# Sixteen shuffle DMAs of each step, issued by three engines instead of one

## The chip, the cores and the metric

The kernel runs on one core of one Trainium2 chip. The metric is the time of one execution on the device, in microseconds (us). A profiled execution gives a trace beside it, whose span runs from its first to its last instruction.

## The reference

The program scores a history of 50 items for each of 512 queries (width D = 256), in two ways, and mixes the results:

```python
act_in = concat([qe, history, qe - history, qe * history], -1)   # 512 x 50 x 1024
h = prelu(act_in @ W1.T + b1, a1); h = prelu(h @ W2.T + b2, a2)
scores = where(mask, (h @ W3.T + b3)[..., 0], -inf)
interest = einsum('bs,bsd->bd', softmax(scores), history)
q, k, v = query @ Wq.T + bq, history @ Wk.T + bk, history @ Wv.T + bv   # 4 heads of 64
mha = softmax(where(mask, q k / 8, -inf)) v;  mha = mha @ out_w.T + out_b
z = concat([interest, mha], -1) @ Wo.T + bo
y = prelu(layernorm(z) * ln_w + ln_b, ao)
```

Everything is float32, apart from the mask terms.

## The kernel before

The 512 queries are cut into 26 sets (`NS`) of 20 (the last has 12), and one step of a software pipeline handles one set at each of its stages. A set's history is 1 MB. It lies in `hist` with history rows on partitions, and the first layer needs it turned (`hT`, features on partitions). The turning is done in two moves. First DVE transposes 32x32 blocks, two instructions for a set (`flip_blocks`, L726: `flip<-hist`), which leaves each block in its own group of 32 partitions. Then 16 DMAs from SBUF to SBUF carry the blocks from partition group i to partition group j (`shuffle`, L234: `hT<-flip`, 64 KB each, 32 partitions by 512 elements). All 16 are issued by SyncE (SP), which also issues the loads of `hist` (`load`, L221).

Every engine has one program, written out by hand, and works through it in order; semaphores tie the engines together. There are six buffers of `hist`, two of `flip` and three of `hT`. For set n:

- SP: `shuffle(n)` waits for `flipped` (the transposes of set n) and for `layer2` of set n-3 (which frees `hT`). Behind it in the program stands `load(n+3)`, which waits for `pool_done` of set n-3, since that set still occupies the buffer of `hist`. Behind the load stands `shuffle(n+1)`.
- DVE, step n: `flip_blocks(n+2)`, then `times_query(n+1, 0)` (L735: `qhT<-hT,qn`, the first instruction that needs all 16 DMAs of set n+1), then `add_query(n)` (L743) and `prelu1(n)` (L750), the masking of set n-1 (L755), `times_query(n+1, 1)` and a reciprocal.
- PE, step n (all through a helper, L321): `first_layer(n)` on `hT` and `qhT`, `scores_of(n-1)`, `pool_rows(n-2)` (`psum<-hist,p_w`, signals `pool_done`), `logits_of(n)`, `second_layer(n)` (`psum<-h,w2T`, which waits for `prelu1(n)`), then two groups of transposes (L411, L386).
- ACT, step n: `spread_query(n+2)` (L628, eight copies that make `qn`), `take_pooled(n-2)` (L659, waits for `pool_done`), `take_exp(n-1)` (L647), `activate2(n)` (L640), copies of heads (L666, L669) and `place_p(n-1)` (L653).
- GpSimd (POOL): constants at the start, then for each of five blocks of sets one power (L313) and, for four of them, the store of the block's output (L316).

What a reader of `hT` waits for is one count of a semaphore of each of the three buffers:

```python
def wait_shuffled(engine, n):
    engine.wait_ge(shuffled[n % 3], 16 * K * K * (n // 3 + 1))
```

Of the kernel before, what the change touches and what calls it, by code (L numbers as in the profile page):

```python
# [20 lines left out]
def at_least(engine, semaphore, count):  # L21

    if count <= 0:
        return
    engine.wait_ge(semaphore, count)


def rec_kernel(nc, mask, query, history, w1_t, wq_t, wk, wv_t, out_w, wo_t, columns, rows, out):
# [10 lines left out]
    J = 2  # L39
# [3 lines left out]
    T = 32  # L43
    K = P // T
    NF = B // (G * E)
    NS = NF + 1
    GB = G * E
# [4 lines left out]
    BLOCKS = ((0, 6), (6, 12), (12, 18), (18, 22), (22, NS))  # L52
    NB = len(BLOCKS) - 1
# [3 lines left out]
    WARM_UP = 24  # L57
    STAY_WARM = 5
    LOGITS, FIRST, SECOND, SOFT, HEADS = 0, 2, 4, 6, 7
    KQ_BANKS = ((0, 1), (7, 5), (4, 3), (0, 1))  # L60
# [7 lines left out]
    with ExitStack() as ctx:  # L68
# [3 lines left out]
        def sem(name):  # L72
            return ctx.enter_context(nc.semaphore(name))
# [3 lines left out]
        flip = sb("flip", [P, 2, K, SLOTS])  # L77
        hT = sb("hT", [P, 3, K, C, J, G, T])
# [74 lines left out]
        y = w1_n[:, 0:2, :, :].rearrange("p f c a -> p (f c a)")  # L153
# [40 lines left out]
        flipped, qn_ready, qhT_ready = sem("flipped"), sem("qn_ready"), sem("qhT_ready")  # L194
        shuffled = [sem(f"shuffled{k}") for k in range(3)]
        layer1, h1_sum, h1_ready = sem("layer1"), sem("h1_sum"), sem("h1_ready")
        layer2, h2_ready = sem("layer2"), sem("h2_ready")
# [9 lines left out]
        stored, last_stored = sem("stored"), sem("last_stored")  # L207
# [3 lines left out]
        def wait_shuffled(engine, n):  # L211

            engine.wait_ge(shuffled[n % 3], 16 * K * K * (n // 3 + 1))

        @block.sync
        def _(sp):
# [10 lines left out]

            def shuffle(n):

                sp.wait_ge(flipped, J * (n + 1))  # L230
                at_least(sp, layer2, n - 2)
                for j in range(K):
                    for i in range(K):
                        sp.dma_start(hT[j * T:(j + 1) * T, n % 3, i, :, :, :, :].rearrange("p c j g t -> p (c j g t)"),  # L234
                                     flip[i * T:(i + 1) * T, n % 2, j, :]).then_inc(shuffled[n % 3], 16)

            for r in range(2):
# [3 lines left out]
            load_weight(wk_n[:, :, :], wk, ld_wk)  # L241
            load(1)
            shuffle(0)
            load(2)
            shuffle(1)
            load(3)
            shuffle(2)
            load_weight(outw_n[:, :, :], out_w, ld_late)
# [4 lines left out]
            for n in range(3, NS):  # L253
                shuffle(n)
                if n + RING - 3 < NS:
                    load(n + RING - 3)
# [8 lines left out]
        def _(pool):  # L265
# [43 lines left out]

            for t in range(NB + 1):  # L310
                side = slice(0, (BLOCKS[t][1] - BLOCKS[t][0]) * GB if t < NB else R_LAST)
                pool.wait_ge(z_moments, 2 * t + 2)
                pool.tensor_tensor(rstd[side, 1:2], rstd[side, 0:1], minus_half[side, :], ALU.pow).then_inc(z_rstd, 1)  # L313
                if t < NB:
                    pool.wait_ge(y_ready, t + 1)
                    pool.dma_start(out[BLOCKS[t][0] * GB:BLOCKS[t][1] * GB, :], y[side, :]).then_inc(stored, 16)  # L316

# [263 lines left out]
        def _(act):  # L581
# [97 lines left out]
            def step(n):  # L679
                here = lambda back: 0 <= n - back < NS  # L680
                if here(-2):
                    spread_query(n + 2)
                if n == 0:
                    keep_rows()
# [19 lines left out]
            act.wait_ge(cleared, 8)  # L704
            spread_query(0)
            act.wait_ge(signs, 4)
            keep_q(0)
            keep_q(1)
            keep_heads(0)
            keep_heads(1)  # L710
            spread_query(1)
            keep_heads(2)
            keep_heads(3)
# [275 lines left out]
```

## Time and profile before

| | us |
|---|---|
| median of 3 runs | 354.58 |
| lowest and highest of them | 350.36, 355.36 |
| the profiled execution, its own time | 352.96 |
| span of its trace | 350.9 |
| DVE busy / PE busy / ACT busy / POOL busy in the span | 190.8 / 268.3 / 123.8 / 13.9 |

A run takes some 2 us more than the span of its trace. An engine's busy time leaves out waits and the issuing of DMAs: a program of SP, which only issues, counts as never busy, and has rows of its own in the trace (SPq, as POOLq and ACTq are the issuing of the other two).

### The profile page before, as it was taken

The page shows a single profiled execution, that of the slowest core. Times are in us where ns is not written, and L with a number is a line of the kernel's source. Part 1 is how long each engine was busy: PE and PEld are TensorE (multiplying, and loading weights), DVE is VectorE, ACT ScalarE, POOL GpSimd, SP SyncE. Part 2 cuts the span into 40 slices and gives each one's busy share as a digit, 9 for nine tenths or more (in the row PEclk, how much of TensorE's full clock was granted, in tenths as well). Part 3 has the DMA queues.
Part 4 walks back from the last instruction along what each step waited for, and adds up shares of the span by engine and source line. Part 5 has one row for each costly group of instructions (what it writes and reads, how often), then busy time and mean ns, then how long its engine had stood idle before and what let it go on. Part 6 is the DMA issues. An engine that isn't in the chain of part 4 may idle for free.

```text
span 350.9 us, 5501 instructions
## 1 busy us (share of the span) xinstructions
PE 268.3 (76%) x1956; PEld 114.3 (33%) x1956; DVE 190.8 (54%) x321; ACT 123.8 (35%) x417; POOL 13.9 (4%) x42
## 2 busy tenths in 40 slices
PE   5776748597884987876949795992993995779984
PEld 5522212243232333322313252341330442224342
DVE  1886542771674556637724765663555557551722
ACT  4243222433441453334404432440450543333250
POOL 8100000000000000000000000000000000000000
PEclk9899858699897898996987999698797898999998
DMA  8857889756776677578666775665577377443000
GB/s 228 272 144 165 219 274 261 197 153 118 213 201 176 114 212 216 142 168 221 180 149 169 204 214 150 166 179 165 137 196 205 82 217 169 112 104 86 0 11 8
DMA packets 37744, 57.88 MB, mean 165 GB/s; under 512 B 9000, under 2 KB 11136, under 8 KB 37718
## 3 DMA queue, kind: packets, MB, share of 16 engines
q1 hardware_dynamic: 35727, 56.29, 60.6%
q0 software_dynamic: 272, 0.84, 0.8%
q10 hardware_dynamic: 1718, 0.41, 0.6%
q8 instruction: 15, 0.25, 0.3%
q14 instruction: 12, 0.09, 0.1%
HBM read 29.72 MB, written 0.52 MB: 86 GB/s over the span
## 4 chain that ended last, share of the span: by engine, by line
SPq 49%; PE 24%; DMA 9%; DVE 9%; issue 8%; POOLq 0%; ACT 0%; POOL 0%; DVEq 0%; ACTq 0%
SPq L234 46%; PE psum L321 22%; DMA hT<-flip 7%; DVE qhT L735 3%; DMA hist<-in_history_dram 2%; DVE h L750 2%; SPq L221 2%; DVE h L743 2%; PE psum L411 2%; PE psum L386 1%; SPq L226 1%; DVE flip L726 1%; DVE query_n L880 0%; DVE w_n L886 0%; DVE w_n L884 0%
## 5 line engine op out<-in xcount | busy, mean ns | idle before, releaser
L735 DVE TENSOR_TENSOR qhT<-hT,qn 128x1024 f32<-128x1024 f32 x52 | 63.4, 1222 | 123.8 <-DMA hT<-flip 123.8
L321 PE MATMUL psum<-h,w2T 64*128 64x500 f32 (+1 forms) x104 | 37.8, 812 | 68.3 <-DVE h L750 68.3
L726 DVE STREAM_TRANSPOSE flip<-hist 128x1024 f32<-128x1024 f32 x52 | 61.3, 1217 | 14.0 <-DMA hist<-in_history_dram 11.2
L321 PE MATMUL psum<-hT,w1T 128*64 128x512 f32 x208 | 60.5, 710 | 2.2 <-DMA hT<-flip 2.2
L321 PE MATMUL psum<-qhT,w1T 128*64 128x512 f32 x208 | 49.3, 595 | 0.0
L647 ACT ACTIVATE log_p<-log_t,small 128x250 f32<-128x250 f32 (+1 forms) x26 | 13.0, 500 | 96.5 <-DVE small L755 96.5
L628 ACT COPY qn<-qT 128x200 f32<-128x200 f32 (+1 forms) x205 | 43.4, 318 | 5.3 <-DVE qhT L735 5.2
L640 ACT ACTIVATE h<-psum,b_s,side_of 128x1000 f32<-128x1000 f32 (+1 forms) x26 | 30.7, 1180 | 24.6 <-PE psum L321 24.6
L659 ACT ACTIVATE pooled<-psum,small 128x256 f32<-128x256 f32 x26 | 12.3, 473 | 65.4 <-PE psum L321 65.4
L321 PEld LDWEIGHTS psum<-h,w2T 64*128 64x128 f32 x104 | 9.6, 225 | 76.1 <-DVE h L750 75.1
L321 PE MATMUL psum<-hist,p_w 125*32 125x256 f32 (+1 forms) x416 | 27.4, 380 | 0.5 <-ACT p_w L653 0.5
L321 PE MATMUL psum<-hT,kq 128*32 128x256 f32 x416 | 27.3, 379 | 0.0
L321 PEld LDWEIGHTS psum<-qhT,w1T 128*64 128x64 f32 x208 | 15.2, 141 | 31.8 <-issue 30.3
L321 PEld LDWEIGHTS psum<-hT,w1T 128*64 128x64 f32 x208 | 15.0, 165 | 28.4 <-issue 22.9
L750 DVE SCALAR_TENSOR_TENSOR h<-h,columns_c 128x500 f32<-128x500 f32 (+1 forms) x26 | 19.1, 733 | 0.9
L743 DVE TENSOR_TENSOR h<-psum,u 128x500 f32<-128x500 f32 (+1 forms) x26 | 17.3, 664 | 2.4 <-PE psum L321 2.4
L321 PEld LDWEIGHTS psum<-hT,kq 128*32 128x32 f32 x416 | 13.4, 109 | 9.6 <-issue 0.8
L321 PEld LDWEIGHTS psum<-hist,p_w 125*32 125x32 f32 (+1 forms) x416 | 12.8, 109 | 9.5 <-ACT p_w L653 1.1
L321 PE MATMUL psum<-h,w_x 128*32 128x250 f32 x200 | 15.7, 385 | 0.0
L313 POOL TENSOR_TENSOR rstd<-rstd,minus_half 120x1 f32<-120x1 f32 (+2 forms) x5 | 3.4, 679 | 292.3 <-DVE rstd L873 292.3
L411 PEld LDWEIGHTS psum<-ident,pooled 128*128 128x128 f32 x52 | 6.1, 164 | 24.7 <-issue 24.2
L411 PE MATMUL psum<-ident,pooled 128*128 128x128 f32 x52 | 13.8, 356 | 0.0
(139 smaller groups left out, 210.8 us busy)
## 6 DMA issues: line engine op xcount, KB each, us to landing
hT<-flip SPq DMA_DIRECT2D x416, 64.0 KB, 2.9
hist<-in_history_dram SPq DMA_DIRECT2D x25, 1024.0 KB, 6.3
hist<-in_history_dram SPq DMA_DIRECT2D x1, 600.0 KB, 5.8
query_n<-in_query_dram SPq DMA_DIRECT2D x2, 256.0 KB, 4.1
woT<-in_wo_t_dram SPq DMA_DIRECT2D x1, 512.0 KB, 4.2
rows_b<-in_rows_dram POOLq DMA_DIRECT2D x1, 384.0 KB, 6.7
out_dram<-w_n POOLq DMA_DIRECT2D x3, 120.0 KB, 2.5
w_n<-in_w_t_dram ACTq DMA_DIRECT2D x1, 256.0 KB, 5.2
```

Of the source, the lines that this page charges most:

```text
L221: sp.dma_start(hist[0:parts, n % RING, :, :, :].rearrange("p g j d -> p g (j d)"), bass.AP(base.tensor, base.offset, [[J * D, parts], [ste ...
L234: sp.dma_start(hT[j * T:(j + 1) * T, n % 3, i, :, :, :, :].rearrange("p c j g t -> p (c j g t)"), flip[i * T:(i + 1) * T, n % 2, j, :]).th ...
L321: return pe.matmul(o, l, r, start=first, stop=last, skip_group_check=True)
L411: ins = pe.transpose(bank[HEADS][:, c * P:(c + 1) * P], pooled[:, c * P:(c + 1) * P], ident[:, :])
L628: ins = act.copy(view(qn, ((n % 2) * C * K + i) * G * T + r0 - i * T, [(K * G * T, C), (T, G), (1, r1 - r0)]), view(qT, n * GB + e, [(B, C ...
L640: act.activation(view(h2, 0, [(P, G * J), (1, w)]), bank_view(SECOND, 0, [(512, J), (P, G), (1, w)]), ACT.Relu, bias=b2_s[:, :], scale=sid ...
L647: act.activation(log_p[:, 0:w], log_t[:, 0:w], ACT.Exp, bias=small[:, n % 2:n % 2 + 1], scale=-1.0, accum_out=small[:, 2 + n % 2:3 + n % 2 ...
L659: act.activation(pooled[:, :], bank[SOFT][:, D:2 * D], ACT.Copy, scale=small[:, 4 + n % 2:5 + n % 2]).then_inc(pooled_kept, 1)
L726: dve.transpose(view(flip, (n % 2) * K * SLOTS + j * G * T, [(J * G * T, C), (SLOTS, K), (1, G * T)]), view(hist, (n % RING) * G * J * D + ...
L735: dve.tensor_tensor(view(qhT, (n % 2) * K * SLOTS + c * J * G * T, dims), view(hT, (n % 3) * K * SLOTS + c * J * G * T, dims), view(qn, (( ...
L743: dve.tensor_tensor(view(h1, 0, [(P, G), (SJ, e), (1, SJ)]), bank_view(FIRST + n % 2, 0, [(P, G), (SJ, e), (1, SJ)]), view(u, n * GB, [(e, ...
L750: dve.scalar_tensor_tensor(valid, valid, a1_c[:, :], valid, ALU.mult, ALU.max).then_inc(h1_ready, 1)
```

## The change

The 16 DMAs of a set are the same transfers in the same numbering, x = 0 to 15, with i = x % 4 the source group and j = x // 4 the destination group. SP now issues x = 0 to 8, ScalarE (ACT) x = 9 to 11 and GpSimd x = 12 to 15. The first two count on `shuffled`, GpSimd's on semaphores of their own, `shuffled_p`; every reader waits for both. In ACT's program the three stand behind `spread_query` of the same set; GpSimd's four stand in a loop over the steps, in which the powers and stores of the blocks are placed between them. Each of the three engines waits by itself for `flipped` and `layer2`.

```diff
+    FROM_SP, FROM_ACT = 9, 12
...
+        shuffled_p = [sem(f"shuffled_p{k}") for k in range(3)]
...
-            engine.wait_ge(shuffled[n % 3], 16 * K * K * (n // 3 + 1))
+            engine.wait_ge(shuffled[n % 3], 16 * FROM_ACT * (n // 3 + 1))
+            engine.wait_ge(shuffled_p[n % 3], 16 * (K * K - FROM_ACT) * (n // 3 + 1))
+
+        def shuffle(engine, n, first, last, landed):
+
+            engine.wait_ge(flipped, J * (n + 1))
+            at_least(engine, layer2, n - 2)
+            for x in range(first, last):
+                i, j = x % K, x // K
+                engine.dma_start(hT[j * T:(j + 1) * T, n % 3, i, :, :, :, :].rearrange("p c j g t -> p (c j g t)"),
+                                 flip[i * T:(i + 1) * T, n % 2, j, :]).then_inc(landed[n % 3], 16)
...
             for n in range(3, NS):
-                shuffle(n)
+                shuffle(sp, n, 0, FROM_SP, shuffled)
                 if n + RING - 3 < NS:
                     load(n + RING - 3)
...
+            for n in range(-2, NS + 1):
+                if n + 2 < NS:
+                    shuffle(pool, n + 2, FROM_ACT, K * K, shuffled_p)
+                for t in range(NB):
+                    if n == BLOCKS[t][1] + 2:
+                        root(t)
+                    if n == min(BLOCKS[t][1] + 3, NS):
+                        pool.wait_ge(y_ready, t + 1)
...
                 if here(-2):
                     spread_query(n + 2)
+                    shuffle(act, n + 2, FROM_SP, FROM_ACT, shuffled)
```

SP's program from the last weight load on, before, where L226 is a weight load, L221 a load of `hist` and L234 a shuffle DMA:

```order
L226 DMA wvT<-in_wv_t_dram 128x2x256
L221 DMA hist<-in_history_dram 128x4x512 x2
L234 DMA hT<-flip 32x512 [waits layer2,flipped]
L234 DMA hT<-flip 32x512 x15
L221 DMA hist<-in_history_dram 128x4x512 [waits pool_done]
```

The same place now:

```order
L238 DMA wvT<-in_wv_t_dram 128x2x256
L233 DMA hist<-in_history_dram 128x4x512 x2
L224 DMA hT<-flip 32x512 [waits layer2,flipped]
L224 DMA hT<-flip 32x512 x8
L233 DMA hist<-in_history_dram 128x4x512 [waits pool_done]
```

Seven DMAs of each set have left SP, and the load with its wait for `pool_done` stands where it stood, between the shuffles of two sets.

ACT's program in the middle of a step before, from the last copies of `spread_query` on:

```order
L628 COPY qn<-qT 128x2x4x11
L628 COPY qn<-qT 128x2x4x21
L628 COPY qn<-qT 128x2x4x4
L628 COPY qn<-qT 128x2x4x25
L659 ACTIVATE pooled<-psum,small 128x256 [waits recips,pool_done]
L647 ACTIVATE log_p,small<-log_t,small 128x250 [waits p_turned,masked]
L640 ACTIVATE h<-psum,b_s,side_of 128x8x125 [waits scores,layer2]
```

The same place now:

```order
L640 COPY qn<-qT 128x2x4x11
L640 COPY qn<-qT 128x2x4x21
L640 COPY qn<-qT 128x2x4x4
L640 COPY qn<-qT 128x2x4x25
L224 DMA hT<-flip 32x512 [waits layer2,flipped]
L224 DMA hT<-flip 32x512 x2
L671 ACTIVATE pooled<-psum,small 128x256 [waits recips,pool_done]
L659 ACTIVATE log_p,small<-log_t,small 128x250 [waits p_turned,masked]
```

Three DMAs and their wait have come between the spreading and `take_pooled`.

POOL's program behind its last constants, before:

```order
L305 DMA rows_b<-in_rows_dram 128x768
L307 MEMSET minus_half 128x1
L313 TENSOR_TENSOR rstd<-rstd,minus_half 120x1 [waits z_moments,half_made]
L316 DMA out_dram<-w_n 120x256 [waits y_ready]
L313 TENSOR_TENSOR rstd<-rstd,minus_half 120x1 [waits z_moments]
```

And now, around the power and the store of the first block:

```order
L224 DMA hT<-flip 32x512 [waits layer2,flipped]
L224 DMA hT<-flip 32x512 x3
L316 TENSOR_TENSOR rstd<-rstd,minus_half 120x1 [waits z_moments]
L224 DMA hT<-flip 32x512 [waits layer2,flipped]
L224 DMA hT<-flip 32x512 x3
L326 DMA out_dram<-w_n 120x256 [waits y_ready]
```

POOL, which had nothing between two blocks, now issues four DMAs for each set, with power and store in between.

## Rows read from the trace of the kernel before

**Rows 1.** The page, part 4: the chain that ended last, by line.
```profile
SPq L234 46%; PE psum L321 22%; DMA hT<-flip 7%; DVE qhT L735 3%; DMA hist<-in_history_dram 2%; DVE h L750 2%; SPq L221 2%; DVE h L743 2%; PE psum L411 2%; PE psum L386 1%; SPq L226 1%; DVE flip L726 1%; DVE query_n L880 0%; DVE w_n L886 0%; DVE w_n L884 0%
```

**Rows 2.** Waits of the engines: us in total, times, longest us.
```profile
DVE qhT L735 <- DMA hT<-flip: 123.8, 26, 8.7
...
PE psum L321 <- DVE h L750: 68.3, 22, 6.7
```

**Rows 3.** Waits of SP, same columns.
```profile
SPq L221 <- PE psum L321: 23.9, 11, 3.7
```

**Rows 4.** The line of the shuffle DMAs: issue in ns, issue to landing in us.
```profile
L234 SPq DMA_DIRECT2D hT<-flip x416: 507/591/1608, 12.3 to 322.4; - x139
...
DMA to landing us min/median/max: 1.9/2.9/8.6
```

**Rows 5.** Timeline of SP: start us, us, what.
```profile
180.76 10.03 SPq L234 DMA_DIRECT2D hT<-flip  x16
193.07 0.37 SPq L221 DMA_DIRECT2D hist<-in_history_dram  x1
193.55 0.51 SPq L234 DMA_DIRECT2D hT<-flip  x1
```

**Rows 6.** The chain in order of time, behind the last of those 16.
```profile
190.20 3.05 DMA hT<-flip
...
193.38 1.23 DVE qhT L735
...
196.03 1.10 PE psum L321 x3
```

**Rows 7.** Timeline of PE, from one second layer to the last matmul before the next.
```profile
171.16 1.11 PE L321 MATMUL psum<-h,w2T 64*128 64x500 f32 x4 [0.75 <-DVE h L750]
...
176.82 1.05 PE L321 MATMUL psum<-hist,p_w 125*32 125x256 f32 x16
...
178.78 0.27 PE L321 MATMUL psum<-same_b,not_row 5*128 5x250 bf16 x1
```

**Rows 8.** Timeline of PE, a second layer late in the run, behind idle time.
```profile
315.86 1.11 PE L321 MATMUL psum<-h,w2T 64*128 64x500 f32 x4 [2.27 <-DVE h L750]
```

**Rows 9.** Windows: stretch, length, busy us, granted clock (PEclk), DMA share, GB/s.
```profile
180.00:190.80 10.80, 6.54 (x22) 2.56 (x24) 6.37 (x9) 3.90 (x14) 0.00 (x0) 0.68 0.80 194
133.40:139.40 6.00, 3.75 (x16) 1.87 (x14) 5.07 (x12) 1.56 (x3) 0.00 (x0) 0.84 0.86 261
305.00:316.00 11.00, 8.03 (x68) 3.26 (x70) 7.21 (x11) 3.75 (x12) 0.00 (x0) 1.00 0.42 103
```

**Rows 10.** Timeline of PE, second layers of step 1 and step 25.
```profile
48.87 1.20 PE L321 MATMUL psum<-h,w2T 64*128 64x500 f32 x2 [6.56 <-DVE h L750]
...
334.94 0.78 PE L321 MATMUL psum<-h,w2T 64*128 64x300 f32 x4
```

**Rows 11.** Timeline of DVE in one step: first product, and the transposes behind the second.
```profile
181.61 1.22 DVE L735 TENSOR_TENSOR qhT<-hT,qn 128x1024 f32<-128x1024 f32 x1 [6.70 <-DMA hT<-flip]
...
185.67 2.35 DVE L726 STREAM_TRANSPOSE flip<-hist 128x1024 f32<-128x1024 f32 x2
```

**Rows 12.** Timeline of ACT in the step of rows 7.
```profile
173.92 1.70 ACT L628 COPY qn<-qT 128x200 f32<-128x200 f32 x8
177.93 0.47 ACT L659 ACTIVATE pooled<-psum,small 128x256 f32<-128x256 f32 x1 [2.32 <-PE psum L321]
```

**Rows 13.** The line of POOL's stores: issue in ns, issue to landing in us.
```profile
L316 POOL DMA_DIRECT2D out_dram<-w_n x4: 568/574/582, 150.6 to 336.7; - x4
...
DMA to landing us min/median/max: 2.0/2.4/3.6
```

**Rows 14.** Timeline of DVE and POOL around the first of these stores.
```profile
150.21 2.36 DVE L726 STREAM_TRANSPOSE flip<-hist 128x1024 f32<-128x1024 f32 x2
...
150.60 0.57 POOL L316 DMA_DIRECT2D out_dram<-w_n  x1 [10.37 <-DVE w_n L886]
```

**Rows 15.** The page: all that the DMA engines moved.
```profile
DMA packets 37744, 57.88 MB, mean 165 GB/s; under 512 B 9000, under 2 KB 11136, under 8 KB 37718
```

More of the change, by code:

```diff
@@ L226, in load_weight @@
                 sp.dma_start(dst, src.rearrange("(t p) d -> p t d", p=P)).then_inc(signal, 16)
[L228 to L235, printed above, removed]
             for r in range(2):
@@ L242, in _ @@
             load(1)
-            shuffle(0)
+            shuffle(sp, 0, 0, FROM_SP, shuffled)
             load(2)
-            shuffle(1)
+            shuffle(sp, 1, 0, FROM_SP, shuffled)
             load(3)
-            shuffle(2)
+            shuffle(sp, 2, 0, FROM_SP, shuffled)
             load_weight(outw_n[:, :, :], out_w, ld_late)
@@ L308, in _, with root @@
             pool.wait_ge(half_made, 1)
-            for t in range(NB + 1):
+            def root(t):
                 side = slice(0, (BLOCKS[t][1] - BLOCKS[t][0]) * GB if t < NB else R_LAST)
@@ L313, in _ @@
                 pool.tensor_tensor(rstd[side, 1:2], rstd[side, 0:1], minus_half[side, :], ALU.pow).then_inc(z_rstd, 1)
-                if t < NB:
-                    pool.wait_ge(y_ready, t + 1)
-                    pool.dma_start(out[BLOCKS[t][0] * GB:BLOCKS[t][1] * GB, :], y[side, :]).then_inc(stored, 16)
+            for n in range(-2, NS + 1):
[6 more added lines that the diff above has]
+                        pool.wait_ge(y_ready, t + 1)
+                        pool.dma_start(out[BLOCKS[t][0] * GB:BLOCKS[t][1] * GB, :],
+                                       y[0:(BLOCKS[t][1] - BLOCKS[t][0]) * GB, :]).then_inc(stored, 16)
+            root(NB)
         @block.tensor
@@ L705, in _ @@
             spread_query(0)
+            shuffle(act, 0, FROM_SP, FROM_ACT, shuffled)
             act.wait_ge(signs, 4)
@@ L711, in _ @@
             spread_query(1)
+            shuffle(act, 1, FROM_SP, FROM_ACT, shuffled)
             keep_heads(2)
```

## The prediction

> **What bounds the kernel now.** I read the chain that ended last first: nearly half of the span is SyncE issuing shuffle DMAs, its next entry is TensorE with 22% [rows 1]. Then the waits: VectorE's first product of a step stands 123.8 us for shuffle DMAs, and TensorE in turn 68.3 us for VectorE [rows 2]. So the step is set by how fast SP gets 16 DMAs out. One issue takes 591 ns [rows 4]; the last of a group begins 190.20 - 180.76 = 9.44 us after the first [rows 5, 6], so the pace is 9.44/15 = 0.63 us.
>
> SP is not the limit all the time: 11 times its load waits, 23.9 us in all, for TensorE [rows 3], and the next set's shuffles stand behind that load. This closes a loop over two steps, which I add up from rows at the full clock:
> - pool_rows ends at 176.82 + 1.05 = 177.87, or 6.71 us after the second layer began [rows 7]
> - load issued 0.05 us later, first shuffle 193.55 - 193.07 = 0.48 us behind it [rows 5]
> - last shuffle 9.44 us behind the first
> - its landing 3.05 us, and 0.13 us to the product [rows 6]
> - product to second layer 196.03 - 193.38 = 2.65 us [rows 6]
>
> The sum is 22.5 us, or 11.26 a step. The trace has (334.94 - 48.87)/24 = 11.92 us [rows 10]; the rest I put to the clock, which stood at 0.68 where TensorE had waited long [rows 9], and to steps that end a block.
>
> **What changes in the loop.** Seven of 16 DMAs leave SP: the last of nine begins 8 x 0.63 = 5.04 us after the first. That removes 4.4 us from the loop: 18.1 us, 9.06 a step. The load with its wait stays in front, so I expect the loop to stay the bound, with SP now waiting longer for TensorE. What else could be late:
>
> - TensorE by itself needs 178.78 + 0.27 - 171.16 = 7.9 us a step [rows 7]. It would idle 1.2 to 1.5 us in each; a second layer behind 2.27 us of idle time still took 1.11 us [rows 8], in a stretch with clock 1.00 [rows 9]. So the slow stretches should go (at 0.68, about midway between the levels of 1.2 and 2.4 GHz, the stretch is a mixture).
> - ACT's three. In a step counted from the second layer, the spreading ends at 173.92 + 1.70 - 171.16 = 4.46 us [rows 12]; the transposes of the set end, counted by the product with 2.65 us to the second layer, at 185.67 + 2.35 - 184.26 = 3.76 us [rows 11]. So the added wait is over before ACT reaches it. Behind it three issues of 0.63 end at about 6.4 us. Queued behind them are take_pooled, which starts at 6.77 us [rows 12] since it waits for TensorE, then the exponential and the second activation. Price zero; the cover is 0.4 us. At SP's slowest issue, 1.6 us [rows 4], they end at 9.3 us; take_pooled then comes 2.5 us late, and the transposes behind the second layer catch some of it: at most 1 us a step.
> - POOL's four. They wait for the same transposes (3.76 us) and must have landed when SP's last does, at 6.71 + 0.05 + 0.48 + 5.04 + 3.05 = 15.3 us. That leaves 11.5 us for four, and a POOL DMA took 0.57 us to issue and 2.4 to land [rows 13]: 4 x 0.57 + 2.4 = 4.7 us if they overlap. Free up to 2.3 us for each. Between blocks POOL's power and store wait for results of the end of a step and are done before the next transposes.
> - The second semaphore adds one wait to readers; the gap of 0.13 us before the product [rows 6] bounds its price, nothing to 0.1 us a step; I take 0.05.
> - DMA traffic. SP's nine now sit within 5 us behind a 1 MB load on the same queue, while today the last of 16 goes out 10 us behind it. I add 0.15 us a step for a landing nearer 3.4 than 3.05 us; the bounds are 1.9 and 8.6 us [rows 4].
> - Steps that end a block have more work on TensorE, which less idle time can absorb: 0.15 us a step.
>
> That makes 9.06 + 0.35 = 9.4 us a step.
>
> Here a rule speaks against the change. The row first: a POOL DMA issued while DVE's transposes ran took its usual 0.57 us [rows 14], so nothing here shows DVE holding POOL up. The Trainium skill (SBUF — State Buffer, "A bandwidth-pool intuition that's wrong") has a GpSimd DMA of about 620 ns take about 3100 ns beside a DVE copy, since both want one port pair; four of these would be an estimated 12.4 us a step, and the run about 359 us by that page. For the transposes the row contradicts it; beside the loop's products and sums no row shown has a POOL DMA, so I keep it as a second cause of the POOL rival below, with a share of its chance.
>
> **The start.** Up to the second layer of step 1 (48.87 us [rows 10]) SP issues three groups; 3 x 7 x 0.63 = 13.2 us less. Part of it is taken by loads of hist and by DVE's and ACT's preparations, which don't move: I take 7.5, bounds 4 and 13.
>
> **The sum.** 48.87 - 7.5 = 41.4 us; 24 steps of 9.4 are 225.6; the tail behind the last second layer, 350.9 - 334.94 = 16 us, is bound by other engines and stays. Span 283.0 us. The profiled run took 2.1 us more than its span: 285.1 us. It was 1.6 us below the median, so on that scale 286.6 us. For other paces the time is 61.0 + 24 x pace.
>
> **The rivals.**
> - *TensorE becomes the bound.* If SP's issues and landings run at their fastest (507 ns and 1.9 us [rows 4]), the loop is 0.05 + 0.48 + 8 x 0.51 + 1.9 + 0.13 + 2.65 + 6.71 = 16.0 us, 8.0 a step, about TensorE's own 7.9; with block ends 8.3: 260 us. For it: less waiting keeps the clock up. Against: 591 ns is the median of 416.
> - *The DMA engines become the bound.* 57.88 MB [rows 15] over 26 steps is 2.23 MB a step. In the densest stretch they moved 261 GB/s at a share of 0.86, in another 194 at 0.80 [rows 9]; filled up, 303 and 242 GB/s, so 7.3 to 9.2 us a step. By the second, shuffles behind the load would land late; midway between median and largest landing (5.7 us) the loop is 20.8 us, 10.4 a step: 311 us. Against: of nine DMAs on SP eight write the first two partition groups, the other seven the other two and go out earlier, so traffic is spread more evenly than now.
> - *POOL works its DMAs off one at a time* (the other side). The trace has no two POOL DMAs close together, so it doesn't show whether they overlap. If each holds POOL until it has landed, 0.57 + 2.4 = 3.0 us [rows 13], four are 11.9 us a step: no gain, 347 to 355 us. With the 2.9 us that shuffles need [rows 4], 3.5 each and 14 us a step, the three groups at the start cost 42 us where they now take 32, and the time is near 400 us. Being held for each DMA by the DVE instruction that runs, at most 1.2 us [rows 11], would make it 0.57 + 1.2 = 1.8 us, which still hides. POOL begins to bind at 2.35 us for a DMA and decides the sign at 2.98. Against: issue and landing are separate rows for POOL as for SP, whose issues plainly don't wait for landings.
> - *ACT is held up.* With the 1 us a step from above: 311 us at worst.
> - *The change doesn't do what it says:* it moves the DMAs, but the load's wait takes the place of the issue time. This is partly in my forecast: without that wait the step would be nearer TensorE's 7.9.
>
> On the general rule, the rows say that issuing is the largest share of the chain [rows 1]. The Trainium skill (DMA: Bandwidth & Descriptors, "Issuing engines are not separate DMA queues") says that issuing from several engines saves only issue time, usually small beside the transfer. The first half agrees with the trace; the second does not, at 0.59 us of issue for each of 416 DMAs.
>
> **How the numbers follow.** Forecast, the SP loop at 8.9 to 9.9 us a step (275 to 299 us): 0.62. TensorE bound (255 to 275): 0.12. DMA bound or ACT held up (299 to 320): 0.17. POOL one at a time or held up: 0.07, of which 0.02 without a gain and 0.05 slower. Something not thought of, slower: 0.02. The range of 8 in 10 takes the forecast, most of the second and of the third: 262 to 316 us. About 2% is what a measurement of this kernel can tell from no change; faster by more has 0.90, within 0.03, slower 0.07.
>
> **What would show it.** Right: SP's rows have nine shuffles to a load and the load waits in nearly every step, some 2 to 3 us each, well above 23.9 us in all; DVE's wait for shuffles falls from 123.8 us to about 60; PE's mean clock rises above 0.95; ACT's take_pooled still waits for TensorE and not for its queue. Wrong: POOL issues of over 2.3 us, or landings of its DMAs that end DVE's wait; shuffle landings with a median above 4 us; ACT's chain (pooled, exponential) releasing TensorE. The forecast fails if the loop through SP's load is not what sets the pace behind the change.

## The result and the profile after

The changed kernel took 320.16 us in the median of four runs (318.91 to 322.11), the kernel before 353.88 us beside it: a ratio of 0.9065, 95% interval 0.898 to 0.915. The direction was right and the size was not: 286.6 us was forecast, and the time lies 4.2 us above the range. The profiled execution took 320.02 us, its span is 318.0 us, where the sum gave 283.0. A ratio leaves out runs over 1.5% longer than the shortest of their kernel, and none is given where too few are left or they lie too far apart.

The lines of the changed kernel: a shuffle is issued in L224, a load in L233; the first product is L750, the transposes L741, most of TensorE L333; the end of the program L69.

The chain that ended last, by engine and by line, answers to [rows 1]:

```profile
PE 34%; SPq 24%; DMA 21%; DVE 12%; issue 6%; DVEq 0%; POOLq 0%; ACT 0%; POOL 0%; ACTq 0%
PE psum L333 30%; SPq L224 21%; DMA hT<-flip 17%; DVE qhT L750 5%; DMA hist<-in_history_dram 4%; DVE h L765 3%; DVE h L758 2%; PE psum L423 2%; SPq L233 2%; DVE flip L741 1%; PE psum L398 1%; SPq L238 1%; DVE query_n L895 0%; DVE w_n L901 0%; DVE w_n L899 0%
```

SP's issuing has fallen from nearly half of the chain to 21%. What took its place is not TensorE alone: the flight of shuffle DMAs now has 17%.

Waits of DVE, PE, ACT and SP (us in total, times, longest), which answer to [rows 2, 3]:

```profile
DVE qhT L750 <- DMA hT<-flip: 70.6, 16, 7.9
PE psum L333 <- DVE h L765: 36.7, 11, 6.8
ACT pooled L671 <- PE psum L333: 59.2, 24, 4.8
SPq L233 <- PE psum L333: 83.9, 20, 9.3
SPq L69 <- PEq L69: 5.8, 1, 5.8
```

VectorE's wait for shuffles came down from 123.8 to 70.6 us. SP's wait in front of its loads rose from 23.9 us to 83.9 us, and it now comes at every one of the loop's 20 loads: the wait took over part of what the issue time gave up. PE's wait is 11 long ones of 3.3 us in the mean, not a short one in every step.

The line of the shuffles (issue in ns), and the page's DMA issues (KB each, median us to landing), which answer to [rows 4]:

```profile
L224 SPq DMA_DIRECT2D hT<-flip x234: 507/591/1702, 12.4 to 276.3; - x117
L224 POOL DMA_DIRECT2D hT<-flip x104: 496/498/569, 13.0 to 273.0; - x104
L224 ACTq DMA_DIRECT2D hT<-flip x78: 514/614/1332, 12.4 to 272.7; - x78
...
hT<-flip SPq DMA_DIRECT2D x234, 64.0 KB, 4.4
hT<-flip POOLq DMA_DIRECT2D x104, 64.0 KB, 3.4
hT<-flip ACTq DMA_DIRECT2D x78, 64.0 KB, 3.8
```

The issue costs are as expected on all three engines. The landing is not: the median of SP's shuffles was 2.9 us before and is 4.4 us now. What counts for the chain is the last shuffle of a group, and there the difference is larger: in the chain of the kernel before its flight has a median of 2.0 us (10 entries from second layer 1 on; the 3.05 us of [rows 6] is the longest of them behind step 4), in the chain of the changed kernel 4.6 us (11 entries).

One turn of the two-step loop, from the chain in order of time (start us, us, what), answers to [rows 6]:

```profile
140.97 2.04 PE psum L333 x4
...
144.06 6.61 PE psum L333 x40
...
150.68 0.37 SPq L233
...
151.15 0.51 SPq L224
...
156.16 4.73 DMA hT<-flip
...
161.08 1.23 DVE qhT L750
...
163.73 1.58 PE psum L333 x3
```

This turn of 22.8 us is one of the two longest behind step 4; the mean is 20.7 (two steps of 10.37).

And the windows: stretch and length, then the busy us of PE, of its weight loads, of DVE, ACT and POOL, then granted clock, DMA share and GB/s. The first four are of this turn, the next three of the whole run cut at the second layers of steps 1, 4 and 25 [rows 9, 10], and the last is of the kernel before, around the last shuffle of rows 6:

```profile
150.10:151.60 1.50, 1.50 (x30) 0.66 (x22) 1.50 (x4) 0.91 (x3) 0.00 (x0) 1.00 0.04 11
151.60:154.00 2.40, 2.40 (x14) 1.11 (x14) 2.40 (x4) 1.17 (x3) 0.00 (x0) 1.00 0.84 242
154.00:156.50 2.50, 2.50 (x16) 0.72 (x10) 0.51 (x1) 2.20 (x12) 1.70 (x4) 1.00 1.05 316
156.50:159.00 2.50, 2.50 (x44) 1.19 (x40) 0.00 (x0) 0.47 (x1) 0.27 (x1) 1.00 1.07 254
...
42.06:78.57 36.51, 28.89 (x210) 12.15 (x209) 19.38 (x29) 13.33 (x44) 5.88 (x12) 0.86 0.80 220
78.57:296.44 217.87, 188.69 (x1482) 77.80 (x1483) 137.25 (x216) 90.31 (x306) 42.09 (x83) 0.94 0.67 180
296.44:318.00 21.56, 9.91 (x108) 5.82 (x106) 4.22 (x14) 4.32 (x15) 1.13 (x2) 0.84 0.03 8
...
189.00:192.00 3.00, 3.00 (x26) 0.88 (x24) 0.00 (x0) 0.65 (x4) 0.00 (x0) 1.00 0.44 107
```

While SP waits, the DMA engines are nearly empty (share 0.04). Then a load of 1 MB and 1 MB of shuffles, SP's nine of one set and the other engines' seven of the next, start within 5.6 us and fill them (1.05, 1.07). The last shuffle is issued inside that burst and takes 4.73 us.

The cuts divide the miss of 35.0 us of span by the terms of the sum:

- start, 42.06 us against 41.4: 0.7 us
- three steps from second layer 1 to 4, 36.51 us against 3 x 9.4 = 28.2: 8.3 us
- 21 steps from 4 to 25, 217.87 us (10.37 each) against 197.4: 20.5 us
- tail, 21.56 us against 16.0: 5.6 us

The tail is one row, the last of the changed kernel against the kernel before (ns, then start us):

```profile
L69 POOLq DRAIN x1: 9594/9594/9594, 308.2 to 308.2; - x1
```

In the kernel before:

```profile
L68 POOLq DRAIN x1: 1106/1106/1106, 346.7 to 346.7; - x1
```

GpSimd's closing instruction ends at 317.8 us, when the last DMA issue of SP, at 310.24 us, is long past; SP stood 5.8 us at the end (the fifth wait above). That row names TensorE's queue (PEq), but SP's closing instruction comes at 317.9 us, right behind the drain, and in the runs below this wait follows the length of the drain.

### The profile page after: what moved, and what is told of

It reads as the page before. It is cut to its first block, busy times and chain, and to the rows that moved or that the text cites. A ratio compares the mean times of both kernels' runs of the same rounds, so it can differ in the third digit from the quotient of the medians.

```text
span 318.0 us, 5599 instructions
## 1 busy us (share of the span) xinstructions
PE 261.8 (82%) x1956; PEld 113.5 (36%) x1956; DVE 190.7 (60%) x321; ACT 123.1 (39%) x417; POOL 65.2 (21%) x146
## 4 chain that ended last, share of the span: by engine, by line
PE 34%; SPq 24%; DMA 21%; DVE 12%; issue 6%; DVEq 0%; POOLq 0%; ACT 0%; POOL 0%; ACTq 0%
PE psum L333 30%; SPq L224 21%; DMA hT<-flip 17%; DVE qhT L750 5%; DMA hist<-in_history_dram 4%; DVE h L765 3%; DVE h L758 2%; PE psum L423 2%; SPq L233 2%; DVE flip L741 1%; PE psum L398 1%; SPq L238 1%; DVE query_n L895 0%; DVE w_n L901 0%; DVE w_n L899 0%
## 5 line engine op out<-in xcount | busy, mean ns | idle before, releaser
L750 DVE TENSOR_TENSOR qhT<-hT,qn 128x1024 f32<-128x1024 f32 x52 | 63.1, 1216 | 72.6 <-DMA hT<-flip 70.6
L224 POOL DMA_DIRECT2D hT<-flip x104 | 51.4, 500 | 168.3 <-DVE flip L741 160.4
L741 DVE STREAM_TRANSPOSE flip<-hist 128x1024 f32<-128x1024 f32 x52 | 61.3, 1215 | 9.0 <-DMA hist<-in_history_dram 9.0
L333 PE MATMUL psum<-h,w2T 64*128 64x500 f32 (+1 forms) x104 | 33.7, 729 | 36.8 <-DVE h L765 36.7
L333 PE MATMUL psum<-hT,w1T 128*64 128x512 f32 x208 | 58.5, 689 | 0.0
L333 PE MATMUL psum<-qhT,w1T 128*64 128x512 f32 x208 | 49.0, 592 | 0.0
L671 ACT ACTIVATE pooled<-psum,small 128x256 f32<-128x256 f32 x26 | 12.3, 474 | 68.3 <-PE psum L333 59.2
L333 PE MATMUL psum<-hT,kq 128*32 128x256 f32 x416 | 28.2, 389 | 2.8 <-issue 2.8
L758 DVE TENSOR_TENSOR h<-psum,u 128x500 f32<-128x500 f32 (+1 forms) x26 | 17.3, 665 | 18.4 <-PE psum L333 18.4
L333 PE MATMUL psum<-hist,p_w 125*32 125x256 f32 (+1 forms) x416 | 27.4, 380 | 0.5 <-ACT p_w L665 0.5
L333 PEld LDWEIGHTS psum<-qhT,w1T 128*64 128x64 f32 x208 | 15.0, 139 | 31.3 <-issue 30.5
L333 PEld LDWEIGHTS psum<-h,w2T 64*128 64x128 f32 x104 | 8.8, 208 | 44.1 <-DVE h L765 41.5
L333 PEld LDWEIGHTS psum<-hT,w1T 128*64 128x64 f32 x208 | 14.6, 158 | 25.1 <-issue 23.1
L333 PEld LDWEIGHTS psum<-hT,kq 128*32 128x32 f32 x416 | 13.6, 111 | 12.7 <-issue 4.0
L333 PEld LDWEIGHTS psum<-hist,p_w 125*32 125x32 f32 (+1 forms) x416 | 12.8, 109 | 9.5 <-ACT p_w L665 1.1
L333 PE MATMUL psum<-h,w_x 128*32 128x250 f32 x200 | 15.7, 385 | 0.0
```

The source lines that it names most:

```text
L224: engine.dma_start(hT[j * T:(j + 1) * T, n % 3, i, :, :, :, :].rearrange("p c j g t -> p (c j g t)"), flip[i * T:(i + 1) * T, n % 2, j, :] ...
L333: return pe.matmul(o, l, r, start=first, stop=last, skip_group_check=True)
L671: act.activation(pooled[:, :], bank[SOFT][:, D:2 * D], ACT.Copy, scale=small[:, 4 + n % 2:5 + n % 2]).then_inc(pooled_kept, 1)
L741: dve.transpose(view(flip, (n % 2) * K * SLOTS + j * G * T, [(J * G * T, C), (SLOTS, K), (1, G * T)]), view(hist, (n % RING) * G * J * D + ...
L750: dve.tensor_tensor(view(qhT, (n % 2) * K * SLOTS + c * J * G * T, dims), view(hT, (n % 3) * K * SLOTS + c * J * G * T, dims), view(qn, (( ...
L758: dve.tensor_tensor(view(h1, 0, [(P, G), (SJ, e), (1, SJ)]), bank_view(FIRST + n % 2, 0, [(P, G), (SJ, e), (1, SJ)]), view(u, n * GB, [(e, ...
```

## The experiments

Times are medians of four runs; the kernel before took 353.46 us beside e1 to e4, 352.76 beside e5 to e8, 355.13 beside e9 to e11 and 355.21 beside e12. The number of a step is that of its set, and a pace is taken from second layer to second layer.

**e1_load_behind: is it SP's load with its wait?** Each load goes one place back, behind the next set's shuffles.

```diff
-            for n in range(4, RING):
+            for n in range(4, RING - 1):
                 load(n)
             for n in range(3, NS):
                 shuffle(sp, n, 0, FROM_SP, shuffled)
-                if n + RING - 3 < NS:
-                    load(n + RING - 3)
+                if n + RING - 4 < NS:
+                    load(n + RING - 4)
```

> The changed kernel with each load of hist moved one place back in SP's program, behind the shuffles of the next set, so that neither its wait for pool_done nor its 1 MB stands in front of them. Theory 1 (the two-step loop through SP's load still sets the pace; its shuffles land late because they stand behind the load's bytes in the same queue): the loop is gone, TensorE's own 7.9 us plus block ends bounds the step, 8.3 to 8.8 us, SP's wait for TensorE nearly gone, time 265 to 285 us. Rival (all DMA traffic together is what makes landings late, wherever the load stands): the step stays above 10 us, 305 to 325 us.

284.6 us (283.63 to 285.99), ratio to before 0.809 (0.803 to 0.815). SP's wait before loads is gone from the list, and it waits for the transposes instead; DVE's wait for shuffles falls to 26.1 us. The stretch from second layer 4 to 25 (us as in the windows above):

```profile
SPq L224 <- DVE flip L741: 42.0, 19, 8.2
...
DVE qhT L750 <- DMA hT<-flip: 26.1, 16, 4.9
...
73.58:260.62 187.04, 179.58 (x1483) 74.81 (x1482) 137.72 (x214) 89.46 (x304) 42.10 (x83) 0.98 0.76 209
```

TensorE is busy for 179.58 of 187.04 us: it has become the bound; many steps take 7.82 us from second layer to second layer, and the mean is 8.91. The landings stayed late (medians of 3.8 us for SP's shuffles, 4.9 for GpSimd's, 5.2 for ScalarE's), so what is gone is the loop and not the traffic. So the loop that the prediction put at the centre is the right one, and it held back some 31 of 218 us.

**e2_bytes_behind: the wait or the bytes?** The wait stays ahead of SP's shuffles, the load's DMA goes behind them.

```diff
             for n in range(3, NS):
+                at_least(sp, pool_done, min(n - 3, NS - RING))
                 shuffle(sp, n, 0, FROM_SP, shuffled)
-                if n + RING - 3 < NS:
-                    load(n + RING - 3)
+                if n + RING - 4 < NS and n > 3:
+                    load(n + RING - 4)
```

> The changed kernel with the wait for pool_done left in front of the shuffles, but the load itself, its bytes, behind them. Theory 1: the loop stays closed through the wait, but the last shuffle lands some 3.1 us after its issue and not 4.6, which gives 9.5 to 10 us a step and 295 to 310 us. Rival (total traffic): landings stay at 4.4 us in the median for SP's shuffles and the time at 320 us.

307.6 us; the profiled run was the shortest at 300.06 us, the three others took 307.4 to 307.9, and no ratio was to be had. In the profiled run SP's shuffles land in 3.4 us, the value that the prediction took, and 21 steps take 198.75 us, 9.46 each, against 9.4 in the prediction:

```profile
hT<-flip SPq DMA_DIRECT2D x234, 64.0 KB, 3.4
...
77.69:276.44 198.75, 180.21 (x1483) 74.60 (x1483) 138.35 (x214) 89.92 (x304) 42.10 (x83) 0.98 0.76 199
```

If all of the other runs' 7.6 us falls there, they have 9.8 a step. Either way the bytes ahead of the shuffles are worth 13 to 20 us, and the wait itself another 15 to 23 (e1).

**e3_before_load_behind: the same edit to the kernel before.** The diff is that of e1, with the load one place back behind sixteen shuffles.

> The kernel before, all 16 DMAs on SP, with only the load moved one place back. Theory 1 says that the loop through the load cost it 11.9 us a step where SP's own work is 16 x 0.63 + 0.6 = 10.7 us: some 24 us less, about 328 us, and SP never waits for TensorE. Rival (issue time is all there is): no gain, 350 us or more.

334.68 us, ratio 0.950 (0.943 to 0.958), a gain of 18.8 us of the 24 that were expected. With sixteen issues on SP the loop's wait is worth 18.8 us; with nine it is worth 35.6 (e1 against the changed kernel). Here the issue itself remains: SP has 69% of the chain.

**e6_pool_only and e7_act_only: one part of the change each.** SP 12 and GpSimd 4, and SP 13 and ScalarE 3, with the waits fitted to the counts.

```diff
-    FROM_SP, FROM_ACT = 9, 12
+    FROM_SP, FROM_ACT = 12, 12
...
```

```diff
-    FROM_SP, FROM_ACT = 9, 12
+    FROM_SP, FROM_ACT = 13, 16
...
```

> Only GpSimd's four moved: SP 12, ACT none, GpSimd four, the load in front as in the changed kernel. Issue theory (each DMA off SP takes 0.63 us out of the two-step loop): 4 x 0.63 / 2 x 24 = 30 us, and 5 at the start, less 5.6 us of drain at the end: 324 to 328 us. Queue theory (once fewer are issued, the last one lands later because the load is still in front of it, so the first ones taken away bring most): 318 to 323 us, with SP's landings still near 3 us.

> Only ACT's three moved: SP 13, ACT three, GpSimd none and no semaphores for it. Issue theory: 3 x 0.63 / 2 x 24 = 23 us and 4 at the start: 325 to 330 us, drain 1.1 us. Queue theory: 318 to 324 us. If ACT's issuing held up its other work: 335 us or more.

e6 took 327.31 us, ratio 0.928 (0.921 to 0.935), e7 324.35 us, ratio 0.919 (0.911 to 0.927): e6 lies in the range of the issue theory, e7 between the two theories. Either part alone has most of the gain. From second layer 1 to 25 the steps were 11.92 us before, 10.98 with three DMAs off SP, 10.85 with four, 10.60 with seven; the prediction's 0.63 us for each DMA, halved since the loop has two steps, would have made 10.97, 10.66 and 9.71. Three are worth their issue time in full, the next four less than a third of it (0.38 of 1.26 us). The landing of SP's shuffles is what grows instead. Its median over all of them is 2.9 us before, then in e7, e6 and the changed kernel 3.5, 3.7 and 4.4 (the lines below); the median of the last ones alone, by the chains, goes from 2.0 to 2.4, 2.9 and 4.6, so most of the growth at the place that counts comes with the last three or four that leave SP:

```profile
hT<-flip SPq DMA_DIRECT2D x338, 64.0 KB, 3.5
```

```profile
hT<-flip SPq DMA_DIRECT2D x312, 64.0 KB, 3.7
```

**e4_keep_warm and e8_keep_warm_aside: how much is the clock?** Twenty transposes, whose results nobody reads, fill TensorE's wait before the second layer: in e4 in every even step from step 2 on, in e8 from step 6 on and not in steps 8, 14, 20 and 24, which end a block. The diff is that of e8; the wait that it moves up makes sure that the bank which the transposes write is free.

```diff
+                at_least(pe, h2_ready, n)
+                if n % 2 == 0 and n > 4 and n not in [k1 + 2 for _, k1 in BLOCKS]:
+                    stay_warm(20, bank[SECOND])
                 pe.wait_ge(h1_ready, n + 1)
-                at_least(pe, h2_ready, n)
```

> The changed kernel with 20 idle transposes on TensorE in every second step, in front of the second layer's wait, where it stands idle 4 to 7 us. Theory (part of what was missing is the clock: idle time comes bunched in every second step, and the work behind it runs at half clock, 2.9 us for a pair of steps): second layers all take 1.11 us, clock above 0.97, 300 to 312 us. Rival (the slow stretches lie beside the loop, or the added work delays it): 318 us or more.

> The changed kernel with the 20 idle transposes only in those second steps that end no block, from step 6 on (in the run with all of them they had delayed the second layers of steps 8, 14, 20 and 24, which do not wait). Theory (bunched idle time lets the clock fall, and that costs some 1.6 us for each pair of steps it happens in): 305 to 313 us. Rival (clock beside the point): 317 to 322 us.

e4 took 318.98 us (314.8 to 325.71, no ratio): a miss. The block steps have little wait to fill (in the changed kernel 2.41, 1.27 and 1.34 us in steps 8, 14 and 20, none in step 24). In e4's trace the steps that lead to 14, 20 and 24 took 0.8, 0.8 and 2.2 us longer than there, and that ate a good part of what the others gained. e8 took 310.43 us (305.99 to 312.3), ratio to before 0.880 (0.873 to 0.887), so some 10 us less than the changed kernel. From second layer 4 on the granted clock was 1.00, with no edit to SP or its DMAs:

```profile
79.07:282.49 203.42, 190.84 (x1602) 86.75 (x1602) 137.12 (x216) 90.69 (x306) 41.95 (x83) 1.00 0.73 193
```

**e12_load_by_gpsimd: why do the shuffles land late?** GpSimd issues loads 6 and later, on semaphores of their own, behind its shuffles of that step; SP keeps the wait of e2.

```diff
...
+                at_least(sp, pool_done, min(n - 3, NS - RING))
                 shuffle(sp, n, 0, FROM_SP, shuffled)
-                if n + RING - 3 < NS:
-                    load(n + RING - 3)
...
                     shuffle(pool, n + 2, FROM_ACT, K * K, shuffled_p)
+                if RING <= n + 4 < NS:
+                    load(pool, n + 4)
```

> The changed kernel with each load from the seventh on issued by GpSimd, in a queue of its own, at the moment at which SyncE issued it; SyncE keeps its wait for the pooled rows ahead of its nine shuffles, and GpSimd issues its four shuffles of that step ahead of the load. What is asked is why SyncE's shuffles land 4.4 us after their issue (median) where they landed 2.9 us after it before. Theory A: load and shuffles, 2 MB, now start together after SyncE's wait and fill the 16 DMA engines (a DMA share of 1.02 to 1.10 from the load to the last landing, after 0.04 during the wait); then it doesn't matter whose queue the load stands in, SyncE's shuffles still land in 4.0 to 4.7 us, the steps from the fourth on take 10.1 to 10.5 us and the time is 314 to 323 us (less some 0.6 us a step if the load's own issue was on the path). Rival B: a shuffle waits for the load ahead of it in its own queue; then SyncE's shuffles land in 2.9 to 3.4 us, as where the load's bytes were moved behind them, the steps take 9.5 us and the time is 298 to 305 us.

329.49 us, ratio to before 0.930 (0.921 to 0.938): 9 us longer than the changed kernel, outside both theories' times, of which 1.5 us is a longer drain. The reading asked for is clear. SP's shuffles still land in 4.8 us although no load stands in their queue, and the DMA engines fill as before:

```profile
hT<-flip SPq DMA_DIRECT2D x234, 64.0 KB, 4.8
...
150.50:152.00 1.50, 1.50 (x30) 0.88 (x32) 1.23 (x2) 0.00 (x0) 0.00 (x0) 1.00 0.00 0
...
157.00:159.50 2.50, 2.50 (x28) 0.96 (x28) 0.00 (x0) 0.68 (x4) 1.27 (x3) 1.00 1.04 288
159.50:162.50 3.00, 1.62 (x26) 0.63 (x18) 0.00 (x0) 0.47 (x1) 0.79 (x1) 1.00 1.15 211
```

So it is not the order in SP's queue that makes them late; what is left is the sharing of the DMA engines, which are full while they fly. Of the 9.8 us by which the profiled span is longer, 6.7 lie in the 21 steps from 4 to 25 (224.53 us against 217.87), where the last shuffles land still later than in the changed kernel (a median of 5.6 us in the chain against 4.6); the reason is open.

**e5_half_pool: the share on GpSimd.** e1 with ten, four and two.

```diff
-    FROM_SP, FROM_ACT = 9, 12
+    FROM_SP, FROM_ACT = 10, 14
...
```

> The changed kernel with the load behind the shuffles, and GpSimd issuing two of 16 (SP ten, ACT four). Theory (GpSimd's last instruction, a drain, took 9.6 us in the changed kernel after 109 DMAs on its queue and 1.1 us in the kernel before after 5: it grows with the number of DMAs issued there, some 0.08 us for each, and ends the run): with 57 DMAs the drain takes about 5.4 us, the end behind the last second layer shrinks from 21.6 to 17 to 17.5 us, 279 to 283 us. Rival (the drain has a fixed price once GpSimd issues in the loop): 9.6 us again, 284 to 286 us.

283.7 us (280.15 to 288.98), ratio 0.797 (0.788 to 0.805). Against e1's 0.809 (0.803 to 0.815) the intervals overlap, so no difference is shown in the time. In the profile the drain is 5.3 us, and the tail 17.3 us against 21.6:

```profile
L69 POOLq DRAIN x1: 5349/5349/5349, 272.6 to 272.6; - x1
```

**e9_weights_behind: the first steps.** The changed kernel, with the three late weights, 1 MB, behind the fourth shuffle.

```diff
-            load_weight(outw_n[:, :, :], out_w, ld_late)
-            load_weight(woT[:, :, :], wo_t, ld_late)
-            load_weight(wvT[:, :, :], wv_t, ld_late)
...
                 shuffle(sp, n, 0, FROM_SP, shuffled)
+                if n == 3:
+                    load_weight(outw_n[:, :, :], out_w, ld_late)
+                    load_weight(woT[:, :, :], wo_t, ld_late)
+                    load_weight(wvT[:, :, :], wv_t, ld_late)
```

> The changed kernel with the three late weight loads (1 MB together) issued behind the fourth shuffle, not ahead of loads 4 and 5. The forecast was 8.3 us short in the first four steps (42.06 to 78.57, 36.5 us against four of 9.4). Theory A: part of that is the wait of the fifth reordering for load 4, which queues behind the weights (4.02 us in the changed kernel's trace); it falls under 1 us, the four steps take 32.5 to 34 us, and the time is 315.5 to 318.5 us. Rival B: the start is held by the shuffles and by second layers at half the clock, and the weights' bytes only take another's place: the four steps still take 36 us or more and the time is 319 to 321 us.

(From second layer 1 to 4 there are three steps, not the four that this text says.) 320.87 us, runs from 314.22 to 321.37, no ratio. Cuts at second layers 1, 4 and 25:

```profile
42.01:75.35 33.34, 29.46 (x209) 12.24 (x208) 19.48 (x30) 13.81 (x46) 5.90 (x12) 0.90 0.89 218
75.35:297.35 222.00, 190.94 (x1483) 78.22 (x1482) 137.31 (x214) 89.70 (x304) 42.09 (x83) 0.92 0.67 178
```

In this run, of 320.88 us, the three steps took 33.34 us, as theory A had it, so the weights did hold them up by 3.2 us. But the other 21 took 4.1 us more, at a lower clock (0.92 against 0.94), and why is open. The median agrees with rival B, though not for the reason that B gives. One run was shorter than both ranges, 314.22 us, and has no profile; so whether moving the weights alone gains anything is not shown.

**e10_all_three and e11_no_gpsimd: what the experiments point to.** Load one place back (e1), weights behind (e9), and ten, five and one; in e11 eleven, five and none.

```diff
-    FROM_SP, FROM_ACT = 9, 12
+    FROM_SP, FROM_ACT = 10, 15
...
```

```diff
-    FROM_SP, FROM_ACT = 9, 12
+    FROM_SP, FROM_ACT = 11, 16
...
```

> Load one place back, late weights behind the fourth shuffle, and SyncE with ten, ScalarE with five and GpSimd with one of the sixteen shuffles. Theory: GpSimd's final drain is 1.10 us plus 0.0816 us for each of 26 shuffles, 3.2 us, which ends ahead of the rest, so the tail is 16.0 us as where GpSimd issues none; second layers 9.0 us apart from 40.3 us on; span 272 us, time 270 to 278 us. Rival: ScalarE's five issues (some 3 us a step) come late, since they stand behind its copies of the queries; then the wait for shuffles is back over 40 us and the time is 283 to 295 us.

> As the run before it, with eleven shuffles on SyncE, five on ScalarE and none on GpSimd. Theory: the drain is 1.10 us as in the kernel before; SyncE needs 11 times 0.59 and a load, 7.1 us a step, still under the 7.82 us of a step that TensorE bounds; the tail is 16.0 us and the time within 2 us of the run with one shuffle on GpSimd, 270 to 280 us. Rival: one issue more on SyncE a step shows in full, since a step is still set by the last shuffle of SyncE: 0.59 us times 26 is 15 us more, 285 to 293 us.

e10 took 274.24 us (273.9 to 281.78), ratio 0.773 (0.765 to 0.780), inside its 270 to 278, and beats both kernels. DVE's wait for shuffles is 23.8 us, so the rival's 40 did not come, though ScalarE's five issues are no longer off the path: they have 7% of the chain. Its granted clock is 1.00 from second layer 1 on, TensorE never pauses in the first three steps, and the tail is 15.96 us, as before the change:

```profile
44.01:70.29 26.28, 26.28 (x209) 11.31 (x208) 19.73 (x30) 12.84 (x43) 1.49 (x3) 1.00 0.92 270
70.29:256.74 186.45, 178.63 (x1483) 73.77 (x1483) 138.62 (x214) 88.93 (x307) 14.19 (x26) 1.00 0.74 212
256.74:272.70 15.96, 9.91 (x108) 5.82 (x106) 4.21 (x14) 4.32 (x15) 1.14 (x2) 1.00 0.04 10
...
L69 POOLq DRAIN x1: 3227/3227/3227, 268.5 to 268.5; - x1
```

e11 took 280.35 us (277.94 to 282.9), ratio 0.785 (0.777 to 0.793). Its two shorter runs, 277.94 and 278.59 us, lie inside the theory's 270 to 280, the other two just above it; the 2 us within which it was to agree with e10 were missed. The drain is 1.10 us as expected. The intervals of e10 and e11 overlap, so what an eleventh issue on SP costs is not settled; 15 us it is not.

## Why the prediction was half right

**What held.** The bound it named was the right one (e1), and that the load's wait would take over part of the issue time was in it. The issue costs were right: 0.59 to 0.63 us on SP, 0.61 on ScalarE, and on GpSimd 0.50 where 0.57 was taken. The start came out at 42.06 against 41.4 us; since the 7.5 us in it were picked between bounds of 4 and 13, that is in part luck. ScalarE was not held up: its row of pooled still waits for TensorE, 59.2 us. GpSimd's DMAs do overlap; four go out in 1.97 us, and in the timelines of GpSimd and VectorE they run beside VectorE's product:

```profile
145.02 1.97 POOL L224 DMA_DIRECT2D hT<-flip  x4 [8.92 <-DVE flip L741]
...
145.79 1.23 DVE L750 TENSOR_TENSOR qhT<-hT,qn 128x1024 f32<-128x1024 f32 x1 [1.06 <-DMA hT<-flip]
```

With 104 issues of 496 to 569 ns, the rival of GpSimd working one at a time is refuted, and so is its second cause. The Trainium skill (SBUF — State Buffer, "A bandwidth-pool intuition that's wrong") has such a DMA grow from about 620 to about 3100 ns beside a VectorE copy. The prediction carried this over to products, which are not copies; beside the product above the issues took their usual time, and the loop has no VectorE copy on which the page's figure could be tested.

**What failed: two terms of the loop.** The prediction's own formula, with the rows of the turn above, gives the trace: 9.70 us from the second layer to the end of pool_rows (144.06 + 6.61 - 140.97), 0.01 to the load (0.05 in the prediction, which the rows named there don't show), 0.47 to the first shuffle, 5.01 to the last, 4.73 landing, 0.19 to the product, 2.65 to the second layer, 22.76 us in all, and the second layers are 163.73 - 140.97 = 22.76 us apart. Against the forecast's terms only two are off: 9.70 for 6.71 and 4.73 for 3.4. The second is typical (a median of 4.6 us). The first is the worst of the turns: one turn earlier the load came 6.76 us after the second layer began (121.09 to 127.85), one turn later 8.35 (163.73 to 172.08).

- *The landing.* "I add 0.15 us a step for a landing nearer 3.4" was the term for DMA traffic, and it was mis-sized. The last of nine goes out 5.5 us after the load, inside the burst of 2 MB that fills the DMA engines; the last of sixteen in the kernel before went out 10.1 us after its load (180.08 to 190.20), when the share had fallen to 0.44. The 3.05 us that the sum began with came from one turn and was itself a long one, beside a median of 2.0 us in that chain; with 2.0 the loop of before sums to 10.7 us a step, and more of its 11.92 is left to the clock. Taking issues off SP brings its last shuffle nearer the load, and the landing gives back what the issue saved: 3 DMAs off SP gain in full, 7 don't (e6, e7). The rival of the DMA engines had this mechanism. That its 10.4 us a step nearly meets the measured 10.37 is luck: it took a landing of 5.7 us where 4.6 was measured, and left out the clock. The text set against it that the traffic would be spread more evenly, since seven of the DMAs go out earlier. They do, but they fall upon the nine of the set before, and the windows show the engines empty in SP's wait and full behind it. That it is not the order in a queue was shown by e12. The Trainium skill (DMA: Bandwidth & Descriptors, "Issuing engines are not separate DMA queues") says that DMAs of all issuing engines run on the same 16 DMA engines; e12's 4.8 us agrees. (The prediction has the trace of before agree with this half already, but there every shuffle came from one engine.)
- *The clock.* "It would idle 1.2 to 1.5 us in each" and "the slow stretches should go" both failed. The loop spans two steps, and nearly all of its slack falls into one of them: TensorE waits 4.17 us before the second layer at 140.97 and then runs at the lower of its two levels for a while, and the next second layer comes with no wait:

```profile
140.97 2.04 PE L333 MATMUL psum<-h,w2T 64*128 64x500 f32 x4 [4.17 <-DVE h L765]
...
143.99 3.49 PE L333 MATMUL psum<-hT,w1T 128*64 128x512 f32 x8
...
151.74 1.11 PE L333 MATMUL psum<-h,w2T 64*128 64x500 f32 x4
...
153.36 1.94 PE L333 MATMUL psum<-hT,w1T 128*64 128x512 f32 x8
```

The windows around it:

```profile
140.97:147.30 6.33, 6.33 (x16) 2.33 (x18) 4.99 (x7) 3.90 (x14) 1.97 (x4) 0.51 0.75 175
147.30:151.74 4.44, 4.44 (x53) 1.72 (x49) 2.46 (x5) 0.98 (x3) 0.00 (x0) 1.00 0.19 52
```

The granted clock is 0.51, the level of 1.2 GHz, for 6.33 us behind the wait, and 1.00 after that. The same work costs 2.04 for 1.11 us and 3.49 for 1.94, and it lies inside the loop, ahead of the pooled rows that release the load. The trace of before had this pattern too. The 0.75 us of idle time in [rows 7] and the 2.27 in [rows 8] are short ones; the second layer ahead of rows 7 reads

```profile
160.58 2.04 PE L321 MATMUL psum<-h,w2T 64*128 64x500 f32 x4 [5.11 <-DVE h L750]
```

In the 21 steps from 4 to 25 TensorE was busy for 195.1 us before and for 188.7 after, where the same work at clock 1.00 takes 178.6 (e10): the change gave back 6.4 of 16.5 us, and the forecast counted on all of them.

The 20.5 us of the 21 steps split by the windows: TensorE is busy for 188.69 us, and for the same work at clock 1.00 for 178.63 (e10), 10.1 us for the clock; it idles 29.2 us where the forecast left 197.4 - 178.6 = 18.8, and the 10.4 us of difference I put to the later landings. The two are not independent, as a late landing makes the long wait: with the bytes behind, the clock is back at 0.98 (e2), and with the clock alone mended 14.5 of the 20.5 us are gone in the profiled run, the shortest of four (e8).

**What failed: the two ends.** The prediction counted the first three steps as steady ones; in the trace of before they took 40.4 us (second layers at 48.87 and 89.30), and only 36.5 now. The late weights hold up load 4 there; without that, with the loads behind and with ten, five and one, they take 26.28 us (e10). And "the tail stays" priced GpSimd's DMAs by their issue alone. Its drain at the end grew from 1.11 to 9.59 us, which is 5.6 us of span. That is a cost of the change with no row in the trace of before that showed its size, but the row of the drain itself, 1.11 us, was there.

**Signs.** Of those named, SP's nine shuffles to a load, waits in nearly every step (83.9 us, 4.2 each instead of 2 to 3) and ScalarE's wait held; DVE's wait was 70.6 us instead of about 60; the mean clock was 0.914, not above 0.95; and the landing median above 4 us, named as a sign of error, came.

## What to carry to other kernels

When a serial issue cost is taken off a loop, the DMAs behind it start closer together: price their landing from a stretch in which the engines are as full as they will be after the change, not from the median of a trace in which issue kept them apart. A wait that stands in an in-order queue ahead of work which doesn't need it is worth moving before work is spread over other queues: here the reordering of one load brought 35.6 us on top of the change. And a loop over two steps put nearly all of its slack into one wait, so look at the waits one by one and not at their mean per step: in the changed kernel the second layers behind waits of 4.17 to 6.80 us took 2.04 us, those behind waits of up to 2.41 us took 1.11, and those between took 1.11 to 1.59.

## What the runs showed of the hardware

GpSimd's drain at the end of the program grew with the number of DMAs that it had issued in the whole run, long landed though they were: 1.10 us for 5 (before, e7, e11), 3.23 for 31 (e10), 5.35 for 57 (e5), 9.59 for 109 (changed kernel, e1, e6) and 11.15 for 129 (e12), that is 0.08 us for each, whether they move 64 KB or, as 20 of e12's do, up to 1 MB. Up to 31 it hid behind the last store; at 57 it cost SP 1.6 us of waiting at the end, at 109 5.8. ScalarE's DMA issues ran beside its own queued copies: in the timeline an issue begins at 144.76 us while a copy of 0.39 us runs from 144.67.
